# Routing tables of a mixture of experts: 16-bit one-hot tables, one comparison for the ranks, and gathers ahead of the block tables

## The chip, the cores and the metric

The kernel runs on one core of one Trainium2 chip. The metric is the time of one execution on the device in microseconds (us), lower is better. Its engines are TensorE (PE, matrix products), VectorE (DVE), ScalarE (ACT), GpSimd (POOL) and SyncE (SP), which issues most transfers; transfers run on 16 shared DMA engines.

## The reference

Two transformer layers over x of shape (32, 64, 256), float32, that is N = 2048 tokens of D = 256:

```python
x = x + _L0_attn_ref(_L0_cond_ref(x, ...), ...)          # per-subject linear, rotary attention
x = x + _L0_ffn_ref(_L0_cond2_ref(x, itok_B_0_2, ...), ...)
x = x + _L1_attn_ref(_L1_cond_ref(x, itok_B_0_7, ...), ...)   # LoRA FFN, attention
x = x + _L1_ffn_ref(_L1_cond2_ref(x, itok_B_0_8, ...), ...)   # adapter, low-rank linear
```

The change lies in `_L0_ffn_ref`, a mixture of 8 experts of which each token takes 4:

```python
logits = x @ router_weight.T + router_bias
topk_logits, topk_idx = jax.lax.top_k(logits, TOP_K)      # TOP_K = 4
topk_w = jax.nn.softmax(topk_logits, axis=-1)
combine = zeros((N, E)).at[arange(N)[:, None], topk_idx].set(topk_w)
gate, up = split(einsum('nd,ejd->nej', x, gate_up_proj) + gate_up_proj_bias, 2)
act = (clip(up, -7, 7) + 1) * min(gate, 7) * sigmoid(1.702 * min(gate, 7))
y = einsum('ned,ne->nd', einsum('nei,edi->ned', act, down_proj) + down_proj_bias, combine)
```

## The kernel before, in words

`build_program` runs the stages one after the other, each a block of five instruction streams, one per engine. A block ends when all five engines have left it; only then does the next begin. The stages are `attention0`, `gated_ffn`, `mix`, `route`, `experts`, `lora_ffn`, `attention1` and `adapter_ffn`. The order within a stream is written by hand, and semaphores order the streams against each other. No scheduler moves anything.

`mix` (L984) weighs the gated outputs, stores the tokens' rows to `m_rows` in device memory (SyncE, eight stores of 256 tokens from the buffers `row`, L1038), and makes the router's logits `lg` of [128, 16, 8]: token t * 128 + p lies in partition p, tile t (PAIRS = 16 tiles), for 8 experts (L1150). Behind the row stores SyncE loads the split weights of experts 1 and 2 into the `ring` (3 MB each, L974) and six small biases into `ringb` (L980, L981), and then waits for the row stores to land. `mix` also makes the constants: `num` (0 to 127 along the columns), `tri`, `late` (tile number - 16) and others.

`route` (L1154) sorts the tokens by expert into blocks of 128 rows. NBK = 71 blocks can occur.

- Ranks: two comparisons of every expert with every other (`is_gt`, and `is_equal` times a triangle for ties), their sum and a reduction over 8, in f32 over 1,024 columns (L1251 to L1255). A token takes the experts of rank under 4.
- A prefix sum on TensorE gives each token its place at its expert; counts give blocks per expert, running ends `cum`, and for each of the 4 ranks the slot of each token, split into a block number `hf` and a row in the block `lf` (L1263 to L1278).
- Four rounds, k = 0 to 3, turn the slots into a table of token indices. VectorE makes H (`m_blockhot`, is the block number b? [128, 16 tiles, 71] f32, L1282) and L (`m_lowhot`, is the row r? [128, 16 tiles, 128] bf16, L1285). ScalarE writes H times the partition number into one half of R (`m_blockval`, L1240), GpSimd H times `late` into the other (L1230). TensorE adds 16 products of L and R, one per tile, into a PSUM bank (L1220). Buffers are double, so round k waits for the products of round k-2. In round 0 VectorE also finishes the softmax weights `cb` (L1289 to L1292), which SyncE stores beside the rows in `m_rows` (L1200).
- Then VectorE makes the block tables: `past`, `hot` (which expert is block b's, for 128 partitions), and on one partition `after`, `slot_of` and `end`, read by TensorE and SyncE as register values (L1293 to L1301), and last the indices `ids` (L1303 to L1306).

`experts` (L1309) goes through the 71 blocks. GpSimd gathers 128 rows by index (`gather`, L1420, three ahead), TensorE transposes them, ScalarE and VectorE split them in high and low parts (`x_hi`, `x_lo`), TensorE makes gate and up (`gate_up`, L1370 and the helper `mm3` at L725 to L727) and the down product, and GpSimd adds the result to `m_sums`. At its start VectorE writes `x_one` and TensorE loads two table values (`expert_of`, L1358, L1359).

## Time and profile before

| | |
|---|---|
| time, median of 3 runs | 1660.55 us (1658.51 to 1662.86) |
| the profiled execution: its time / its span | 1661.82 / 1660.0 us |
| busy in the span: PE, PEld | 1498.7 us (90%), 1336.0 us (80%) |
| DVE, ACT, POOL | 963.3 us (58%), 673.2 us (41%), 744.4 us (45%) |
| `route`, first VectorE instruction to last | 806.83 to 846.55 us |
| `experts`, first expert product | 852.84 us |
| TensorE's granted clock, mean | 0.941 of full speed |

The shares are means over stages with different limits. TensorE is busy for 90% of the span, but in the 50 us around `route` it is nearly idle; what the change is worth is read from the time line of that stretch. In the rows, a time line gives the start in us from the span's start, the duration in us, engine, line and operation, what is written and read, and in brackets how long the engine had been idle and what ended it. "SPq" is SyncE issuing a transfer, "xN" a count.

### The profile page before, as it was taken

The page shows a single profiled execution, that of the slowest core. Times are in us where ns is not written, and L with a number is a line of the kernel's source. Part 1 is how long each engine was busy: PE and PEld are TensorE (multiplying, and loading weights), DVE is VectorE, ACT ScalarE, POOL GpSimd, SP SyncE. Part 2 cuts the span into 40 slices and gives each one's busy share as a digit, 9 for nine tenths or more (in the row PEclk, how much of TensorE's full clock was granted, in tenths as well). Part 3 has the DMA queues.
Part 4 walks back from the last instruction along what each step waited for, and adds up shares of the span by engine and source line. Part 5 has one row for each costly group of instructions (what it writes and reads, how often), then busy time and mean ns, then how long its engine had stood idle before and what let it go on. Part 6 is the DMA issues. An engine that isn't in the chain of part 4 may idle for free. (4 is left out here: it accounts for less than half of the span.)

```text
span 1660.0 us, 31227 instructions
## 1 busy us (share of the span) xinstructions
PE 1498.7 (90%) x10778; PEld 1336.0 (80%) x10778; DVE 963.3 (58%) x1700; ACT 673.2 (41%) x1389; POOL 744.4 (45%) x558
## 2 busy tenths in 40 slices
PE   5899999996999999997459999999995999999987
PEld 4799999996999889997448888888884788777776
DVE  5544444442888885435767776777774322276635
ACT  3355555554666663333123333333332311133354
POOL 3444445554777771101247666776773300022123
PEclk9899999997999999997569999999997799999978
DMA  6233334445544440002503444444335100031001
GB/s 216 71 129 117 118 128 141 140 163 208 189 153 153 153 170 22 2 2 86 199 17 50 124 124 121 119 84 93 51 50 140 44 1 0 4 75 37 2 8 45
DMA packets 98932, 155.49 MB, mean 94 GB/s; under 512 B 20657, under 2 KB 70466, under 8 KB 97758
## 3 DMA queue, kind: packets, MB, share of 16 engines
q1 hardware_dynamic: 85150, 134.58, 23.7%
q0 software_dynamic: 13632, 18.91, 7.1%
q8 instruction: 94, 1.54, 0.4%
q14 instruction: 56, 0.46, 0.1%
HBM read 112.28 MB, written 41.18 MB: 92 GB/s over the span
## 5 line engine op out<-in xcount | busy, mean ns | idle before, releaser
L1432 POOL DMA_INDIRECT m_sums<-x_y,m_ids x71 | 114.6, 1613 | 54.2 <-issue 19.2
L1427 POOL TENSOR_TENSOR x_af<-x_gu,x_sg 128x512 f32<-128x512 f32 x71 | 96.6, 1360 | 68.9 <-DVE x_gu L1506 59.9
L914 DVE TENSOR_TENSOR hl<-hf,hh 128x256 fp32r<-128x256 f32 x152 | 126.4, 832 | 0.2 <-ACT hh L883 0.2
L380 POOL TENSOR_TENSOR e_lo<-e_raw,e_hi 128x512 fp32r<-128x512 f32 x48 | 60.5, 1284 | 145.4 <-ACT e_hi L600 145.4
L948 DVE TENSOR_TENSOR hf<-bank,ge 128x256 f32<-128x256 f32 x152 | 63.9, 421 | 105.0 <-ACT ge L890 103.3
L1450 ACT ACTIVATE x_hi<-bank 128x256 fp32r<-128x256 f32 x71 | 27.3, 384 | 232.2 <-PE bank L1382 232.2
L890 ACT ACTIVATE ge<-bank 128x256 f32<-128x256 f32 x152 | 58.4, 384 | 151.5 <-PE bank L727 151.3
L358 POOL TENSOR_TENSOR qk<-rc,rs 128x512 f32<-128x512 f32 x64 | 81.1, 1278 | 69.8 <-DVE rs L665 68.6
L725 PE MATMUL bank<-ring,x_hi 128*128 x284 | 112.1, 395 | 0.0
L727 PE MATMUL bank<-ring,x_lo 128*128 x284 | 111.8, 394 | 0.0
L726 PE MATMUL bank<-ring,x_hi 128*128 x284 | 111.0, 391 | 0.0
L725 PE MATMUL bank<-xgh,w0h 128*128 128x256 f32 x304 | 87.7, 289 | 19.3 <-DVE xgl L961 11.9
L725 PE MATMUL bank<-hh,w2h 128*128 128x256 f32 x304 | 88.1, 290 | 6.4 <-DVE hl L914 5.0
L1499 DVE TENSOR_TENSOR x_picked<-x_rows,m_hot 128x8 f32<-128x8 f32 x71 | 70.4, 992 | 31.8 <-ACT x_y L1466 31.8
L1486 DVE TENSOR_SCALAR x_ga<-bank 128x512 f32<-128x512 f32 x71 | 49.1, 691 | 67.1 <-PE bank L727 67.1
L727 PE MATMUL bank<-xgh,w0l 128*128 128x256 f32 x304 | 86.5, 285 | 0.0
L726 PE MATMUL bank<-xgl,w0h 128*128 128x256 f32 x304 | 86.5, 284 | 0.0
L725 PE MATMUL bank<-xgh,w1h 128*128 128x256 f32 x304 | 86.4, 284 | 0.0
L726 PE MATMUL bank<-xgl,w1h 128*128 128x256 f32 x304 | 86.3, 284 | 0.0
L727 PE MATMUL bank<-xgh,w1l 128*128 128x256 f32 x304 | 86.2, 284 | 0.0
L726 PE MATMUL bank<-hl,w2h 128*128 128x256 f32 x304 | 86.0, 283 | 0.0
L727 PE MATMUL bank<-hh,w2l 128*128 128x256 f32 x304 | 85.9, 283 | 0.0
(381 smaller groups left out, 4789.1 us busy)
## 6 DMA issues: line engine op xcount, KB each, us to landing
ring<-m_split SPq DMA_DIRECT2D x8, 3072.0 KB
m_split<-e_hi SPq DMA_DIRECT2D x48, 256.0 KB, 3.4
m_split<-e_lo SPq DMA_DIRECT2D x48, 256.0 KB, 3.8
w0s<-in_c_Wi SPq DMA_DIRECT2D x11, 1024.0 KB, 7.5
w1s<-in_c_Wi SPq DMA_DIRECT2D x11, 1024.0 KB, 7.5
w2s<-in_c_Wo SPq DMA_DIRECT2D x11, 1024.0 KB, 5.6
wsub<-in_c_wT SPq DMA_DIRECT2D x32, 256.0 KB, 3.3
e_raw<-in_m_guT SPq DMA_DIRECT2D x32, 256.0 KB, 4.4
```

The source lines that it names most:

```text
L358: pool.tensor_tensor(qk[:, ch * 512:(ch + 1) * 512], rc[ch % 2][:, :], rs[ch % 2][:, :], ALU.add).then_inc(a_add, 1)
L380: pool.tensor_tensor(e_lo[n % 3][:, :], e_raw[n % 3][:, :], e_hi[n % 3][:, :].bitcast(F32), ALU.subtract).then_inc(e_los, 1)
L725: pe.matmul(out, w[0], x[0], start=start, stop=False)
L726: pe.matmul(out, w[0], x[1], start=False, stop=False)
L727: return pe.matmul(out, w[1], x[0], start=False, stop=stop)
L890: act.activation(ge[f % 2][:, :], banks[f % 2][:, 0:SW], ACT.Gelu_apprx_tanh).then_inc(b_ge, 1)
L914: dve.tensor_tensor(hl[m % LAG][:, :], hf[m % 2][:, :], hh[m % LAG][:, :].bitcast(F32), ALU.subtract).then_inc(b_hl, 1)
L948: dve.tensor_tensor(hf[f % 2][:, :], banks[2 + f % 2][:, 0:SW], ge[f % 2][:, :], ALU.mult).then_inc(b_hf, 1)
L1427: pool.tensor_tensor(af[b % 2][:, :], gu[b % 2][:, :], sg[b % 2][:, :], ALU.mult).then_inc(x_a, 1)
L1432: pool.indirect_dma_start(scr[3], bass.IndirectOffsetOnAxis(ap=ids[:, b:b + 1], axis=0), y[b % 2][:, :], None, bounds_check=N + P - 1, com ...
L1486: dve.tensor_scalar(ga[b % 2][:, :], banks[2 * (b % 2)][:, :], LIMIT, None, ALU.min)
L1499: dve.tensor_tensor(wp[b % 2][:, :], xg[b % 4][:, D:], hot[:, b, :], ALU.mult).then_inc(x_pick, 1)
```

## The change

It rewrites the routing and moves work across the two boundaries around it.

- Ranks from one comparison: `over` = is j's logit above e's, times a triangle j > e or j < e, in bf16; summed along one axis (`lost`) and along the other (`won`), and rank = lost + e - won.
- `num` is copied by ScalarE in `mix` into two bf16 tables repeated per tile (`lowx`, `blkx`). H, L, R, `hf`, `lf`, `late` and `tri` are bf16, and in H, L and R the tile is the innermost index, so that all inputs of VectorE run along consecutive 2-byte elements. TensorE's products now read L and R at a step of 16 elements.
- The `late` half of R moves from GpSimd to VectorE.
- The ring and bias loads move from the end of `mix` to the start of `route`, biases first; the waits for the row stores and for the store of `cb` move from SyncE to GpSimd, which issues the first three gathers in `route` as soon as `ids` is written.
- `ids` comes before the block tables and takes three instructions, not four. `past` in `route` is made for one partition only, and `past` and `hot` for 128 partitions move to the start of `experts`. `row`, `xg` and some semaphores get a longer life.

```diff
@@ mix @@
-                load_ring(sp, scr, 1, ring, m_ring)
-                load_ring(sp, scr, 2, ring, m_ring)
-                sp.wait_ge(g_bias_out, 64)
-                sp.wait_ge(g_bias_zero, 1)
-                for e in range(RING):
-                    load_ring_bias(sp, scr, e, ringb, m_ring)
-                for k in range(4):
-                    sp.wait_ge(g_out[k], 16 * (U // 4))
...
+                act.wait_ge(g_const, 1)
+                act.activation(lowx[:, :, :], bcast(num[:, :], 2, PAIRS), ACT.Copy)
+                act.activation(blkx[:, :, :], bcast(num[:, 0:NBK], 2, PAIRS), ACT.Copy)
...
@@ route @@
-        L = [sb(f"m_lowhot{k}", [P, PAIRS, P], BF16) for k in range(2)]
-        H = [sb(f"m_blockhot{k}", [P, PAIRS, NBK]) for k in range(2)]
-        R = [sb(f"m_blockval{k}", [P, PAIRS, 2, NBK], BF16) for k in range(2)]
+        L = [sb(f"m_lowhot{k}", [P, P, PAIRS], BF16) for k in range(2)]
+        H = [sb(f"m_blockhot{k}", [P, NBK, PAIRS], BF16) for k in range(2)]
+        R = [sb(f"m_blockval{k}", [P, 2, NBK, PAIRS], BF16) for k in range(2)]
...
             def _(sp):
+                sp.wait_ge(b_out[0], 64)
+                sp.wait_ge(b_out[1], 1)
+                for e in range(RING):
+                    load_ring_bias(sp, scr, e, ringb, m_ring)
+                load_ring(sp, scr, 1, ring, m_ring)
+                load_ring(sp, scr, 2, ring, m_ring)
                 sp.wait_ge(r_cb, 1)
                 sp.dma_start(scr[2][0:N, D:].rearrange("(t p) e -> p t e", p=P), cb[:, :, :]).then_inc(m_cb, 16)
-                sp.wait_ge(m_cb, 16)
...
-                        mm = pe.matmul(banks[2][:, 0:2 * NBK], L[k % 2][:, t, :], R[k % 2][:, t, :, :].rearrange("p a b -> p (a b)"),
+                        mm = pe.matmul(banks[2][:, 0:2 * NBK], L[k % 2][:, :, t], R[k % 2][:, :, :, t].rearrange("p a b -> p (a b)"),
...
-                for k in range(TOP_K):
-                    pool.wait_ge(r_hot, k + 1)
-                    wait(pool, r_tab, k - 1)
-                    pool.tensor_tensor(R[k % 2][:, :, 1, :], H[k % 2][:, :, :], bcast(late[:, :], 2, NBK),
-                                       ALU.mult).then_inc(r_tile, 1)
+                for k in range(4):
+                    pool.wait_ge(g_out[k], 16 * (PAIRS // 8))
+                pool.wait_ge(m_cb, 16)
+                pool.wait_ge(r_done, 1)
+                for b in range(3):
+                    gather_rows(pool, scr, ids, xg, x_rows, b)
...
-                dve.tensor_tensor(cmp[0][:, :, :, :], bcast(lg[:, :, :], 2, EM), bcast(lg[:, :, :], 3, EM), ALU.is_gt)
-                then(dve.tensor_tensor(cmp[1][:, :, :, :], bcast(lg[:, :, :], 2, EM), bcast(lg[:, :, :], 3, EM), ALU.is_equal))
-                then(dve.tensor_tensor(cmp[1][:, :, :, :], cmp[1][:, :, :, :], bcast(tri[:, :, :], 1, PAIRS), ALU.mult))
-                then(dve.tensor_tensor(cmp[0][:, :, :, :], cmp[0][:, :, :, :], cmp[1][:, :, :, :], ALU.add))
-                then(dve.tensor_reduce(rank[:, :, :], cmp[0][:, :, :, :], AX.X, ALU.add))
+                then(dve.tensor_tensor(over[:, :, :, :], bcast(lg[:, :, :], 2, EM), bcast(lg[:, :, :], 3, EM), ALU.is_gt))
+                then(dve.tensor_tensor(over[:, :, :, :], over[:, :, :, :], bcast(tri[:, :, :], 1, PAIRS), ALU.mult))
+                dve.tensor_reduce(lost[:, :, :], over[:, :, :, :], AX.X, ALU.add)
+                then(dve.tensor_reduce(won[:, :, :], over[:, :, :, :].rearrange("p t e j -> p t j e"), AX.X, ALU.add))
+                then(dve.tensor_tensor(lost[:, :, :], lost[:, :, :], bcast(num[:, 0:EM], 1, PAIRS), ALU.add))
+                then(dve.tensor_tensor(rank[:, :, :], lost[:, :, :], won[:, :, :], ALU.subtract))
...
                 for k in range(TOP_K):
                     wait(dve, r_row, k - 1)
-                    wait(dve, r_tile, k - 1)
-                    dve.tensor_tensor(H[k % 2][:, :, :], bcast(hf[:, k, :], 2, NBK), bcast(blk, 1, PAIRS),
+                    dve.tensor_tensor(H[k % 2][:, :, :], bcast(hf[:, k, :], 1, NBK), blkx[:, :, :],
                                       ALU.is_equal).then_inc(r_hot, 1)
                     wait(dve, r_tab, k - 1)
-                    dve.tensor_tensor(L[k % 2][:, :, :], bcast(lf[:, k, :], 2, P), bcast(low, 1, PAIRS),
+                    dve.tensor_tensor(L[k % 2][:, :, :], bcast(lf[:, k, :], 1, P), lowx[:, :, :],
                                       ALU.is_equal).then_inc(r_low, 1)
+                    dve.wait_ge(r_hot, k + 1)
+                    dve.tensor_tensor(R[k % 2][:, 1, :, :], H[k % 2][:, :, :], bcast(late[:, :], 1, NBK),
+                                      ALU.mult).then_inc(r_tile, 1)
...
@@ experts @@
+                dve.tensor_tensor(past[:, :, :], bcast(cum[:, :], 1, NBK), bcast(consts[0][:, 0:NBK], 2, EM), ALU.is_le).then_inc(x_past, 1)
+                dve.wait_ge(x_past, 1)
+                dve.tensor_tensor(hot[:, :, 1:EM], past[:, :, 0:EM - 1], past[:, :, 1:EM], ALU.subtract)
+                dve.tensor_scalar(hot[:, :, 0:1], past[:, :, 0:1], -1.0, 1.0, ALU.mult, ALU.add).then_inc(x_past, 1)
+                dve.wait_ge(x_past, 2)
```

VectorE, from the last round of `route` to its first `x_lo` in `experts`, before the change (`m_lowhot` is L, `m_blockval` is R):

```order
L1285 TENSOR_TENSOR m_lowhot<-m_lf,m_num 128x2048
L1293 TENSOR_TENSOR m_past<-m_cum,m_num 128x568
L1294 TENSOR_TENSOR m_hot<-m_past 128x71x7
L1295 TENSOR_SCALAR m_hot<-m_past 128x71
L1296 TENSOR_REDUCE m_num_of<-m_past 1x71
L1297 TENSOR_TENSOR m_past<-m_past,m_delta 1x71x7
L1298 TENSOR_REDUCE m_ps<-m_past 1x71
...
L1304 TENSOR_SCALAR m_idf<-bank 128x71
L1305 TENSOR_TENSOR m_idf<-m_idf,bank 128x71
L1306 TENSOR_TENSOR m_ids<-m_idf,m_empty 128x71
```

The same place on VectorE now:

```order
L1292 TENSOR_TENSOR m_lowhot<-m_lf,m_low_numbers 128x2048
L1295 TENSOR_TENSOR m_blockval<-m_blockhot,m_late 128x1136
L1304 TENSOR_SCALAR m_empty<-bank,cols 128x71
L1305 SCALAR_TENSOR_TENSOR m_idf<-bank,m_empty 128x71
L1306 SCALAR_TENSOR_TENSOR m_ids<-bank,m_idf 128x71
L1307 TENSOR_TENSOR m_past<-m_cum,m_num 1x568
L1308 TENSOR_REDUCE m_num_of<-m_past 1x71
...
L1490 TENSOR_SCALAR x_one<-cols 128x128
L1491 TENSOR_TENSOR x_past<-m_cum,m_num 128x568
L1493 TENSOR_TENSOR m_hot<-x_past 128x71x7
L1494 TENSOR_SCALAR m_hot<-x_past 128x71
```

The indices `m_ids` went ahead of the tables, a half of R came to VectorE, and `past` and `hot` for 128 partitions went behind the boundary (the branch) into `experts`.

SyncE, from the row stores at the end of `mix` to the store of `cb` in `route`, before:

```order
L1038 DMA m_rows<-row 128x2x256 x8
L974 DMA ring<-m_split 128x6144 x2
L980 DMA ringb<-m_split_bias 2x1024
L981 DMA ringb<-m_split_down_bias 2x256
...
L1024 UNCONDITIONAL_BRANCH
L1197 UNCONDITIONAL_BRANCH
L1200 DMA m_rows<-cb 128x16x8
```

And now:

```order
L1042 DMA m_rows<-row 128x2x256 x8
L1028 UNCONDITIONAL_BRANCH
L1198 UNCONDITIONAL_BRANCH
L986 DMA ringb<-m_split_bias 2x1024
L987 DMA ringb<-m_split_down_bias 2x256
...
L980 DMA ring<-m_split 128x6144 x2
L1207 DMA m_rows<-cb 128x16x8
```

All eight loads went behind the boundary (the two branches) and stand ahead of the store of `cb`, the biases first.

## Rows read from the trace of the kernel before

**Rows 1.** Time line of SyncE and VectorE where `mix` ends and `route` begins.

```profile
803.25 0.96 SPq L974 DMA_DIRECT2D ring<-m_split  x2
...
805.91 0.30 SPq L981 DMA_DIRECT2D ringb<-m_split_down_bias  x1
...
803.80 0.29 DVE L1150 TENSOR_TENSOR lg<-bank,rb 128x128 f32<-128x128 f32 x1 [8.38 <-PE bank L1079]
...
806.83 1.23 DVE L1251 TENSOR_TENSOR m_cmp<-lg 128x1024 f32<-128x1024 f32 x1 [2.74 <-PEq L1024]
```

**Rows 2.** Time line of VectorE, the ranks and the small chain.

```profile
809.23 1.22 DVE L1253 TENSOR_TENSOR m_cmp<-m_cmp,m_tri 128x1024 f32<-128x1024 f32 x1
...
811.74 1.22 DVE L1255 TENSOR_REDUCE rank<-m_cmp 128x128 f32<-128x1024 f32 x1
...
813.00 0.23 DVE L1256 TENSOR_SCALAR selb<-rank 128x128 bf16<-128x128 f32 x1
...
815.11 0.29 DVE L1264 TENSOR_TENSOR m_many<-m_cnt,m_hund 128x128 f32<-128x128 f32 x1
```

**Rows 3.** Time line of the rounds: VectorE, ScalarE, GpSimd, and the last products.

```profile
819.22 1.34 DVE L1282 TENSOR_TENSOR m_blockhot<-m_hf,m_num 128x1136 f32<-128x1136 f32 x1
...
820.48 2.29 DVE L1285 TENSOR_TENSOR m_lowhot<-m_lf,m_num 128x2048 bf16<-128x2048 f32 x1
...
820.59 1.26 ACT L1240 ACTIVATE m_blockval<-m_blockhot,cols 128x1136 bf16<-128x1136 f32 x1 [6.37 <-DVE m_blockhot L1282]
...
820.64 4.07 POOL L1230 TENSOR_TENSOR m_blockval<-m_blockhot,m_late 128x1136 bf16<-128x1136 f32 x1 [13.64 <-DVE m_blockhot L1282]
...
822.68 2.18 DVE L1289 TENSOR_TENSOR cb<-cb,sel 128x128 f32<-128x128 f32 x1
...
825.71 1.33 DVE L1282 TENSOR_TENSOR m_blockhot<-m_hf,m_num 128x1136 f32<-128x1136 f32 x1
...
829.16 3.23 DVE L1282 TENSOR_TENSOR m_blockhot<-m_hf,m_num 128x1136 f32<-128x1136 f32 x1
...
842.02 2.05 PE L1220 MATMUL bank<-m_blockval,m_lowhot 128*128 128x142 bf16 x16 [3.29 <-POOL m_blockval L1230]
```

**Rows 4.** Time line of VectorE, block tables and indices.

```profile
843.93 0.66 DVE L1297 TENSOR_TENSOR m_past<-m_past,m_delta 1x497 f32<-1x497 f32 x1
...
845.61 0.27 DVE L1303 TENSOR_SCALAR m_empty<-bank,cols 128x71 f32<-128x71 f32 x1
...
846.32 0.23 DVE L1306 TENSOR_TENSOR m_ids<-m_idf,m_empty 128x71 int32<-128x71 f32 x1
```

**Rows 5.** Time line where `experts` begins: VectorE, GpSimd, TensorE.

```profile
846.87 0.23 DVE L1480 TENSOR_SCALAR x_one<-cols 128x128 fp32r<-128x128 f32 x1 [0.32 <-PEq L1196]
...
847.97 1.27 POOL L1420 DMA_INDIRECT x_rows<-m_rows,m_ids  x1 [6.09 <-issue]
...
850.87 1.01 POOL L1420 DMA_INDIRECT x_rows<-m_rows,m_ids  x1 [0.30 <-issue]
...
851.13 0.69 PE L1382 MATMUL bank<-ident,x_rows 128*128 128x128 f32 x2 [7.05 <-DMA x_rows<-m_rows,m_ids]
...
852.84 0.79 PE L1370 MATMUL bank<-ringb,x_one 128*128 x1 [1.02 <-DVE x_lo L1493]
```

**Rows 6.** Stretch: us, then PE, PEld, DVE, ACT, POOL busy; PEclk, DMA share, GB/s.

```profile
803.20:820.00 16.80, 2.01 (x35) 1.85 (x34) 12.44 (x27) 0.31 (x1) 0.20 (x1) 0.50 0.97 389
```

**Rows 7.** Time line of `mix`: ScalarE's exponential, VectorE's copy at a step.

```profile
777.49 0.26 ACT L1097 ACTIVATE z<-z 128x64 f32<-128x64 f32 x1 [4.24 <-DVE z L1133]
...
769.09 0.23 DVE L1107 COPY gi<-eo 128x64 f32<-128x64 f32 x1 [0.82 <-PEq L102]
```

**Rows 8.** Line L1342, SyncE's load of a table value: ns min/median/max.

```profile
L1342 SPq TENSOR_LOAD <-m_end x5: 427/438/455, 847.1 to 1081.1; - x5
L1342 SPq FUSED_REGOPS  x5: 147/152/155, 847.5 to 1081.6; - x5
L1342 SPq SEQ_ASSERT  x5: 18/18/18, 847.8 to 1081.8; - x5
```

More of the change, by code:

```diff
@@ L151, in build_program @@
+                g_out = [sem(f"g_rows_out{k}") for k in range(4)]
+                b_out = [sem("g_expert_bias_out"), sem("g_expert_bias_zeroed")]
                 m_ring = [sem(f"m_ring{k}_in") for k in range(RING)]
-                mix(nc, io, banks, sb, sem, xT, eo, sT, lg, ident, cols, scr, ring, ringb, m_ring, consts, g_w, g_in)
+                mix(nc, io, banks, sb, sem, xT, eo, sT, lg, ident, cols, scr, ring, ringb, m_ring, consts, row, g_out, b_out, g_w, g_in)
+            xg = [sb(f"x_rows{k}", [P, D + EM], F32, c) for k in range(4)]
@@ L154, in build_program @@
+            x_rows = [sem(f"x_rows_in{k}") for k in range(4)]
             zT = sb("zT", [P, KT, N], F32, c0, "right")
             acc = zT[:, :, :].rearrange("p k n -> p (k n)").rearrange("p (t d) -> p t d", d=D)
-            route(nc, io, banks, sb, sem, lg, cols, scr, tables, consts, sem("m_weights_out"))
+            route(nc, io, banks, sb, sem, lg, cols, scr, tables, consts, ring, ringb, m_ring, sem("m_weights_out"), g_out, b_out, xg, x_rows)
             z_in = [sem(f"z_in{t}") for t in range(NTB)]
-            experts(nc, io, banks, sb, sem, xT, ident, cols, scr, ring, ringb, m_ring, tables, acc, z_in)
+            experts(nc, io, banks, sb, sem, xT, ident, cols, scr, ring, ringb, m_ring, tables, consts, acc, z_in, xg, x_rows)
@@ L981, in load_ring_bias, with mix @@
     sp.dma_start(ringb[0:2, k, 2 * IM:].bitcast(F32), scr[4][:, e, :]).then_inc(m_ring[k], 16)
[L984 removed]
+def mix(nc, io, banks, sb0, sem, xT, eo, sT, lg, ident, cols, scr, ring, ringb, m_ring, consts, row, g_out, b_out, g_w, g_in):
     with ExitStack() as c:
@@ L997, in mix @@
         ew = [sb(f"ew{k}", [P, TB]) for k in range(2)]
-        row = [sb(f"row{k}", [P, 2, D]) for k in range(4)]
         wrap = sb("m_wrap", [P, EM])
@@ L1151, in _, with route @@
                                   bcast(rb[:, :], 1, PAIRS), ALU.add).then_inc(g_done, 1)
-def route(nc, io, banks, sb0, sem, lg, cols, scr, tables, consts, m_cb):
-    ids, after, slot_of, end, hot = tables
+def route(nc, io, banks, sb0, sem, lg, cols, scr, tables, consts, ring, ringb, m_ring, m_cb, g_out, b_out, xg, x_rows):
+    ids, after, slot_of, end, hot, cum = tables
     with ExitStack() as c:
@@ L1159, in sb @@
             return sb0(name, shape, dt, c)
-        num, upper, tri, late, hund, delta = consts
-        low, blk, kk = num[:, :], num[:, 0:NBK], num[:, 0:TOP_K]
+        num, upper, tri, tril, late, hund, delta, lowx, blkx = consts
+        blk, kk = num[:, 0:NBK], num[:, 0:TOP_K]
         ones = sb("m_ones", [P, P], BF16)
-        cmp = [sb(f"m_cmp{k}", [P, PAIRS, EM, EM]) for k in range(2)]
+        over = sb("m_over", [P, PAIRS, EM, EM], BF16)
+        won = sb("m_won", [P, PAIRS, EM])
+        lost = sb("m_lost", [P, PAIRS, EM])
         rank = sb("rank", [P, PAIRS, EM])
@@ L1316, in experts @@
         one = sb("x_one", [P, P], F32R)
-        xg = [sb(f"x_rows{k}", [P, D + EM]) for k in range(4)]
         wp = [sb(f"x_picked{k}", [P, EM]) for k in range(2)]
@@ L1331, in experts @@
         x_pick, x_wt = sem("x_weight_picked"), sem("x_weight")
-        x_rows = [sem(f"x_rows_in{k}") for k in range(4)]
+        past = sb("x_past", [P, NBK, EM])
+        x_past = sem("x_blocks_past")
         def on(b):
@@ L1433, in add @@
                                             bounds_check=N + P - 1, compute_op=ALU.add).then_inc(x_z, 16)
-                for b in range(3):
-                    gather(b)
                 for i in range(NBK + 2):
```

61 lines of the change are left out of this document (30 added, 31 removed).

## The prediction

> **What bounds the kernel now.** I read the time line of each engine around the routing first, because the change touches nothing else. Between the last product of the gating (`mix`) and the first expert product at 852.84 us, TensorE has almost nothing to do: the kernel waits for a chain on VectorE. Four stretches of it matter, and the reader can follow each in the rows. (1) The logits are ready at 804.09, but `route` starts at 806.83: SyncE first issues two ring loads and six bias loads, the last ending at 806.21, and a block ends only when every engine has left it [rows 1]. (2) Five passes of 1,024 columns give the ranks at 813.00 [rows 2]. (3) The small chain from there ends at 819.22 with the first of four rounds of one-hot tables; the indices are done at 846.55 [rows 3, 4]. (4) From there to the first expert product it is 6.3 us more [rows 5]. TensorE runs at 0.50 of its clock (1.2 GHz) all through [rows 6]. The experts behind are a chain of equal blocks, so what the prologue saves moves the end by the same amount.
>
> In the rounds VectorE is not alone at fault. A round is 1.3 us for H and 2.3 for L, but GpSimd needs 4.07 for its half of R, and while it runs a VectorE instruction on two inputs stands still: H takes 3.23 instead of 1.33, and the 128-column product of `cb` takes 2.18 where such a product otherwise takes 0.29 [rows 2, 3]. So GpSimd both paces the rounds and stretches VectorE.
>
> **The change part by part.** *End of the gating.* The eight loads leave `mix`. SyncE's last row store is issued by 803.2, so the last to arrive is VectorE at 804.09. The boundary before the experts took 0.32 us after VectorE's last instruction [rows 4, 5]; I take 804.4 for the start of `route`, 2.4 earlier (2.1 if it takes the 0.6 seen behind SyncE). The two new ScalarE copies (1,136 and 2,048 columns: 1.26 from the row for R, and some 2.1 at the same rate, 3.4 together) go where ScalarE sat idle for 4.24 before the exponential; they cost nothing, and 0 to 0.5 if slower [rows 3, 7].
>
> *The loads in their new place.* Biases first (1.9 us of issuing), then rings: the 6.3 MB start at about 806.4 instead of 803.3. They moved at 389 GB/s and took about 17 us [rows 6], so they end near 823. The store of `cb`, now issued about 819.5 on the same queue, stands behind them and lands near 826. GpSimd waits for it, and for the row stores, before the first gather; with indices at 830 there are 4 us of slack.
>
> *Ranks.* Before: 806.83 to 813.00, 6.17. After: comparison 1.26; product with the 16-bit triangle; two sums over 1,024 columns, 1.15 and 1.25; two operations on 128 columns at 0.33 each [rows 2]. The product is the first instruction whose operands are all of two bytes. No row has such a two-input instruction, so it is bounded: 1.26 if it goes at a column per cycle as every f32 one does, 0.7 if two bytes an element let two through (512 columns' worth; 497 took 0.66 [rows 4]). I take the lower end, here and below. The row that speaks for it is the copy into `gi`: 64 f32 columns read at a step took 0.23, as a two-input one of that kind would, while a one-input pass of 128 takes barely as long as that (`selb`, 0.23, beside 0.29 with two inputs) [rows 2, 7]: the engine does have a double rate where its ports allow. Sum 5.04, so 1.1 saved. The second sum reads at a step of 8 elements; 0 to 0.7 more. One added wait behind `cum` costs 0.1. First round starts at 804.4 + 5.04 + 6.32 = 815.8 (before 819.22).
>
> *Rounds.* Per round VectorE now makes H (1,136), L (2,048) and its own half of R (1,136), all two-byte with the tile innermost. Half the columns: 568 take some 0.73, 1,024 take 1.22; overlapped by 0.08 each as in the rows, that is 0.67 + 1.14 + 0.67 = 2.5. At a column per cycle it is 1.25 + 2.2 + 1.25 = 4.7. GpSimd's 4.07 and its stall of VectorE are gone; ScalarE's 1.26 lies beside L. The four steps on `cb` stay in round 0 and shrink from 3.0 to 1.15, since 2.18 becomes 0.32. Four rounds: 10.0 + 1.15 = 11.2. Behind the last R come 16 products, 2.05 [rows 3], 0.15 of hand-over, and three instead of four index steps, 0.8 (four took 0.94 [rows 4]). 14.2 in all against 27.3: indices at 830.0, 16.5 earlier.
>
> The Trainium skill ("VectorE: DVE Perf Modes", section on the perf-mode tier table) gives a two-input instruction on 2,048 bf16 columns 1,224 ns and on f32 2,293. By it the sum is the one taken here; without it each round is 2.2 longer. No run here shows it yet.
>
> *The stepped operands of TensorE.* Each of the 64 products now reads both operands with 16 elements between columns. No product of the trace does that. Bounds: nothing, since at 1.2 GHz a column has 0.83 ns and the 16 products of a round need only 2.05 of its 2.5 us; or double, 4.1, in which case TensorE paces the rounds. A gain is excluded, as columns and count are the same. The nearest row, the stepped `gi` copy, shows VectorE at its single rate, no worse; so I take nothing.
>
> *Gathers first, tables later.* Before: block starts about 846.8, three gathers issued until 851.88, the first landed and transposed at 851.13 [rows 5]. Now GpSimd starts them at 830.0 in `route`; by the same durations the first has landed at 834.3, but GpSimd leaves the block only after the third, at 835.1. The one-partition tables (0.7 for `past`, three of 0.7, three small: 3.3) run beside that and end at 833.4; if gathers hold VectorE up as GpSimd's R did, 1 to 2 later, still about hidden. So the experts start at 835.5. What is late next: TensorE's two loads of table values, formerly hidden behind the gather. SyncE's cost 0.44 + 0.15 + 0.02 each [rows 8]; two are 1.3. VectorE's `past` and `hot` for 128 partitions (0.73 + 0.68 + 0.23 behind `x_one`, 1.7) end in their shadow. Then transposes, hi and lo as before, 1.7. First expert product at 838.5, that is 8.5 behind the indices instead of 6.3: 2.2 given back.
>
> **Sum.** -2.4 (boundary) -1.0 (ranks, less the added wait) -13.1 (rounds and indices) +2.2 (start of the experts) = -14.3. The profiled execution took 1661.8 (span 1660.0 and 1.8 around it), 1.3 over the median of 1660.55. 1661.8 - 14.3 = 1647.5 against that one, 1646.2 against the median; I say 1646.5.
>
> **Rivals.** (a) *TensorE pays for the step.* If a product takes 0.256 instead of 0.128, a round of TensorE is 4.1: the chain is 2.6 + 4 x 4.1 and ends 4.9 later than taken: 1651.4. For: 32 bytes between columns; against: the half clock leaves it time. The Trainium skill ("Advanced Engine Details and Errata", section SBUF Cachelines) says a read that goes to another 16-byte line each time pays a penalty; that is this rival, and it speaks against this layout. Chance 0.16.
>
> (b) *VectorE does not double.* Four rounds of 4.7 and 0.5 in the ranks: 9.3 back, 1655.8. For: no row shows it for two inputs. Chance 0.07.
>
> (c) *Slower.* The same place as (a), priced higher: the gain of 14.3 is used up when the 16 products take 6.3 instead of 2.05, 0.39 us each, three times as long. At four times, 8.2 a round, the chain is 2.6 + 32.8 = 35.4 against 13.4, 22 lost: 1668. Against: nothing in the trace loses more than its double rate on a stepped read. Chance 0.04.
>
> (d) *GpSimd's gathers do not hold the block.* If the queue passes the end of the block while descriptors are being made, the experts start at 833.8 and the first product is at 836.8: 1644.8. Chance 0.10.
>
> (e) *The store of `cb` comes late.* If the rings move at half their rate beside the bias loads, they end at 840, `cb` at 843, and 13 of the 14 are lost. It is the price if the 4 us of slack go; against it, these loads ran at 389 GB/s with the same engines busy. Chance 0.03: about 1659.
>
> **How the numbers follow.** The forecast itself has 0.60, with a spread of some 2 us from the runs (1658.5 to 1662.9) and from the bounds of small terms. About 5 us (0.3%) is what a measurement can tell from no change. Faster by more: forecast, (a), (d) and a part of (b), 0.91; within: the rest of (b), (e), 0.05; slower: (c), 0.04. The range takes in (d) and (a): 1642 to 1653.
>
> **What would show it.** In the changed kernel: `route` starting about 0.3 behind the logits; H at 0.75, L at 1.2, R at 0.75 (1.33, 2.3, 1.33 would be (b)); 16 products per round in 2.05 or 4.1 (a, c); the first gather's end and the start of the experts right behind the third (or before it, d); the wait of the first gather ended by the indices, not by the store of `cb` (e); first expert product 8.5 behind the indices. It is wrong if the experts' blocks themselves change their pace, which nothing in the change asks for.

## The result, and the profile after

| | before | after |
|---|---|---|
| time, median of 20 runs each | 1662.0 us (1658.51 to 1665.29) | 1657.08 us (1652.43 to 1661.49) |
| ratio, with its 95% interval | | 0.9971 [0.9964, 0.9978] |
| span of the profiled execution | 1660.0 us | 1655.2 us |
| logits ready to first expert product | 48.75 us | 44.22 us |
| TensorE's granted clock, mean | 0.941 | 0.941 |

The change saves 4.9 us, 0.29%. The forecast was a saving of 14.3, to 1646.5, and the measured time lies outside its range of 1642 to 1653. The third and fourth rows of the table place what was gained. From the logits to the first expert product the changed kernel is 4.5 us shorter. The profiled spans differ by 4.8, but that is not the same gain: in the changed kernel's trace the logits happen to be ready 0.9 earlier (803.21, against 804.09), and the first expert block is 0.6 longer (end of this section); 4.5 + 0.9 - 0.6 is the 4.8. The 0.9 is not the change's: it is there, at 0.8, before `mix` reaches the new copies, and over the traces of this document the end of the logits lies anywhere from 802.67 to 805.60. So the times of the traces are compared by their distance from the end of the logits (L1150).

The time line of VectorE and SyncE at the boundary and in the ranks, of the changed kernel:

```profile
803.55 0.25 SPq L986 DMA_DIRECT2D ringb<-m_split_bias  x1
...
805.33 0.82 SPq L980 DMA_DIRECT2D ring<-m_split  x2
...
802.92 0.29 DVE L1150 TENSOR_TENSOR lg<-bank,rb 128x128 f32<-128x128 f32 x1 [8.37 <-PE bank L1075]
803.54 1.23 DVE L1258 TENSOR_TENSOR m_over<-lg 128x1024 bf16<-128x1024 f32 x1 [0.32 <-PEq L1028]
804.80 0.69 DVE L1259 TENSOR_TENSOR m_over<-m_over,m_tri 128x1024 bf16<-128x1024 bf16 x1
805.52 1.22 DVE L1260 TENSOR_REDUCE m_lost<-m_over 128x128 f32<-128x1024 bf16 x1
806.66 1.90 DVE L1261 TENSOR_REDUCE m_won<-m_over 128x128 f32<-128x1024 bf16 x1
```

Against [rows 1], the 2.74 of waiting at the boundary have become 0.32. Against [rows 2], the product with the triangle takes 0.69 where a pass over 1,024 columns took 1.22: it runs at the double rate. The two sums read the same 1,024 columns; the one that reads them in order takes 1.22, the one that steps by 8 elements (16 bytes) takes 1.90.

The rounds, on VectorE and then TensorE. The first three rows are the tables H, L and R of round 0, the fourth is L of the last round:

```profile
815.59 0.75 DVE L1289 TENSOR_TENSOR m_blockhot<-m_hf,m_block_numbers 128x1136 bf16<-128x1136 bf16 x1
816.26 1.22 DVE L1292 TENSOR_TENSOR m_lowhot<-m_lf,m_low_numbers 128x2048 bf16<-128x2048 bf16 x1
817.40 0.74 DVE L1295 TENSOR_TENSOR m_blockval<-m_blockhot,m_late 128x1136 bf16<-128x1136 bf16 x1
...
826.92 1.23 DVE L1292 TENSOR_TENSOR m_lowhot<-m_lf,m_low_numbers 128x2048 bf16<-128x2048 bf16 x1 [1.67 <-PE bank L1226]
...
835.37 0.29 DVE L1304 TENSOR_SCALAR m_empty<-bank,cols 128x71 f32<-128x71 f32 x1 [6.56 <-PE bank L1226]
...
835.96 0.23 DVE L1306 SCALAR_TENSOR_TENSOR m_ids<-bank,m_idf 128x71 int32<-128x71 f32 x1
...
818.28 17.05 PE L1226 MATMUL bank<-m_blockval,m_lowhot 128*128 128x142 bf16 x64 [7.15 <-DVE m_blockval L1295]
```

The tables cost what was forecast: 0.75, 1.22 and 0.74, against 1.34 and 2.29 and GpSimd's 4.07 in [rows 3]. But VectorE now waits for TensorE in round 3 (1.67), and behind the last table for 6.56. The row of TensorE says why. It is no longer four groups of 16 products in 2.05 us with idle time between them, but all 64 in one piece of 17.05 us, 0.266 each instead of 0.128. A time line joins instructions that follow each other with no gap or a very small one: a count of 64 where four times 16 are programmed, with the other engines waiting for it, is the sign of an engine that has become the bound. The line's own view (columns: ns min/median/max, then us of the first and last start) agrees:

```profile
L1226 PEld LDWEIGHTS bank<-m_blockval,m_lowhot x64: 142/147/182, 818.3 to 834.6; 128*128 128x128 bf16 x64
L1226 PE MATMUL bank<-m_blockval,m_lowhot x64: 436/445/452, 818.3 to 834.9; 128*128 128x142 bf16 x64
```

A matmul's record is longer than its pitch because neighbours overlap, so the record (0.445) is for comparison only and the pitch (17.05 / 64) is the price. The records of the products were 0.323 in the kernel before, those of the weights 0.151. The weights stay at 0.147, which points to the other operand, the moving one; the runs below test it.

The start of the experts, time lines of GpSimd, VectorE and TensorE:

```profile
837.20 1.27 POOL L1318 DMA_INDIRECT x_rows<-m_rows,m_ids  x1 [33.50 <-DVE m_ids L1306]
...
840.10 1.01 POOL L1318 DMA_INDIRECT x_rows<-m_rows,m_ids  x1 [0.30 <-issue]
...
839.17 0.15 DVE L1313 TENSOR_SCALAR m_end<-m_cum 1x8 int32<-1x8 f32 x1
843.70 0.23 DVE L1490 TENSOR_SCALAR x_one<-cols 128x128 fp32r<-128x128 f32 x1 [4.38 <-PEq L1197]
...
845.64 0.69 PE L1395 MATMUL bank<-ident,x_rows 128*128 128x128 f32 x2 [10.31 <-issue]
...
847.43 0.79 PE L1383 MATMUL bank<-ringb,x_one 128*128 x1 [1.10 <-DVE x_lo L1508]
```

The indices are done at 836.19, the last table at 839.32, the last gather is issued at 841.11, and yet the next block starts at 843.6. What the engines do at the end of the block `route` is listed in the view of line L1197 (a DRAIN is an engine waiting for its own work; the first number is its length in ns):

```profile
L1197 POOLq DRAIN  x1: 5077/5077/5077, 838.0 to 838.0; - x1
L1197 DVEq DRAIN  x1: 381/381/381, 839.0 to 839.0; - x1
...
L1197 DVEq EVENT_SEMAPHORE  x1: 21/21/21, 843.6 to 843.6; - x1
```

GpSimd's ends at 843.1, 2.0 us behind the issue of the third gather.

The experts themselves: the first product of the second expert block, before and then after. Behind it the pace is the same in both: ten blocks in, VectorE's `x_lo` is 4.84 us earlier in the changed kernel, as the second block's first product is 4.85 earlier.

```profile
859.37 0.50 PE L1370 MATMUL bank<-ringb,x_one 128*128 x1 [1.02 <-DVE x_lo L1493]
```

```profile
854.52 0.49 PE L1383 MATMUL bank<-ringb,x_one 128*128 x1 [1.02 <-DVE x_lo L1508]
```

From the first block's first product [rows 5] that is 6.53 before and 7.09 after. The first block starts at half the clock, and it ends the sooner the earlier the clock rises (rows in the last section); here it lost 0.6, and 4.0 of the 4.5 are left. Neither sum nor rivals had this term. The medians differ by 4.9, with an interval of 3.7 to 6.0, which holds the 4.0.

### The profile page after: what moved, and what is told of

Read it like the earlier page. It is cut to its first block and busy times, and to the rows that moved or that the text cites. A ratio compares the mean times of both kernels' runs of the same rounds, so it can differ in the third digit from the quotient of the medians.

```text
span 1655.2 us, 31227 instructions
## 1 busy us (share of the span) xinstructions
PE 1509.2 (91%) x10778; PEld 1338.9 (81%) x10778; DVE 956.8 (58%) x1706; ACT 675.8 (41%) x1391; POOL 727.6 (44%) x554
## 5 line engine op out<-in xcount | busy, mean ns | idle before, releaser
L1318 POOL DMA_INDIRECT x_rows<-m_rows,m_ids x71 | 77.3, 1088 | 45.2 <-DVE m_ids L1306 33.5
L1514 DVE TENSOR_TENSOR x_picked<-x_rows,m_hot 128x8 f32<-128x8 f32 x71 | 74.8, 1053 | 31.3 <-ACT x_y L1476 31.3
```

The source lines that it names most:

```text
L1318: pool.indirect_dma_start(xg[b % 4][:, :], None, scr[2], bass.IndirectOffsetOnAxis(ap=ids[:, b:b + 1], axis=0), bounds_check=N + P - 1).th ...
L1514: dve.tensor_tensor(wp[b % 2][:, :], xg[b % 4][:, D:], hot[:, b, :], ALU.mult).then_inc(x_pick, 1)
```

## The experiments

Two theories were on the table after the result. *The operand's step*: TensorE pays for reading its moving operand R with 32 bytes between columns; that is the bigger part. *The start of the experts*: the gathers moved into `route` hold its end. All kernels are changed from the kernel after, except where said.

### The step of the products' operands

`step2` keeps 2-byte tables and VectorE's rate, but puts two tiles innermost instead of 16, so that columns lie 4 bytes apart:

```diff
-        L = [sb(f"m_lowhot{k}", [P, P, PAIRS], BF16) for k in range(2)]
-        R = [sb(f"m_blockval{k}", [P, 2, NBK, PAIRS], BF16) for k in range(2)]
+        L = [sb(f"m_lowhot{k}", [P, PAIRS // GL, P, GL], BF16) for k in range(2)]
+        R = [sb(f"m_blockval{k}", [P, PAIRS // GR, 2, NBK, GR], BF16) for k in range(2)]
```

with GL = GR = 2, and H and the tables of numbers likewise.

> The changed kernel with one edit: in L, H and R only two tiles lie innermost, not 16, so TensorE's products read both operands at a step of 2 elements (4 bytes) instead of 16 (32 bytes); VectorE still reads and writes runs of two-byte elements. In the changed kernel the 64 products took 17.05 us without a gap, 0.266 each, against 0.128 before. Theory (the step costs): products back to 0.128 each, 2.05 for 16, hidden under VectorE's round of 2.5; the last product ends about 13.4 us behind the start of the first H instead of 19.7, and the kernel is some 6 us faster than the changed one, about 1651 where that takes 1657. Rival (something else slows them, such as VectorE writing the tables at the same time, or the products queueing without idle time): products stay at 0.266 and the time stays. A second rival: with runs of only two elements VectorE loses its double rate; then H takes 1.3 instead of 0.75, L 2.2 instead of 1.2, and the gain falls to nothing or less.

Measured: 1650.52 us (1648.4 to 1655.17, 6 runs), ratio to before 0.9941 [0.9925, 0.9956]. TensorE's time line:

```profile
818.63 2.05 PE L1227 MATMUL bank<-m_blockval,m_lowhot 128*128 128x142 bf16 x16 [7.16 <-DVE m_blockval L1296]
822.22 2.05 PE L1227 MATMUL bank<-m_blockval,m_lowhot 128*128 128x142 bf16 x16 [1.54 <-DVE m_blockval L1296]
824.68 1.88 PE L1227 MATMUL bank<-m_blockval,m_lowhot 128*128 128x142 bf16 x16 [0.40 <-DVE m_blockval L1296]
827.13 1.22 PE L1227 MATMUL bank<-m_blockval,m_lowhot 128*128 128x142 bf16 x16 [0.58 <-DVE m_blockval L1296]
```

The groups are four again, each waiting for VectorE, at the old 2.05. The first expert product comes 36.8 behind the logits, 7.4 earlier than in the changed kernel, and the time falls by 6.6. From the first H to the last product it takes 12.41, where some 13.4 was expected. VectorE's tables are unchanged, so its double rate does not need the 16 tiles. The last two groups are shorter than 2.05 because TensorE's clock rose, on which more below; that, and not the step, gives 0.8 of the 7.4.

Which operand is it? `l16r2` leaves L (the stationary operand, loaded as weights) at a step of 16 elements and puts R at 2; `l2r16` is its mirror.

```diff
-GL, GR = 2, 2
+GL, GR = 16, 2
```

> The changed kernel with R and H in pairs of tiles (the moving operand read at a step of 2 elements), while L, the stationary one, keeps its step of 16. Theory (the moving operand's step costs, since the durations of the weight loads, 147 ns against 151 before, did not rise while those of the products went from 323 to 445): 0.13 per product, 2.1 for 16. Rival (the stationary operand's step costs): 0.266 stays. If both cost, something between.

> The changed kernel with L in groups of 2 tiles (its operand at a step of 2 elements) while R keeps its step of 16: the mirror of the run with L at 16 and R at 2. Theory (the moving operand R alone pays): 64 products in one piece of some 17.0 us, 0.266 each, first expert product 44 behind the logits' end, span about 1655. Rival (the price needs both operands at 16 elements, since either run with R at a small step had it gone): 4 groups of 2.05 to 2.1, product at 37, span about 1648.

One execution each. The first row is `l16r2`'s last group, and the second fence is `l2r16`'s only one:

```profile
826.44 2.09 PE L1227 MATMUL bank<-m_blockval,m_lowhot 128*128 128x142 bf16 x16 [0.37 <-DVE m_blockval L1296]
```

```profile
817.89 16.67 PE L1227 MATMUL bank<-m_blockval,m_lowhot 128*128 128x142 bf16 x64 [7.16 <-DVE m_blockval L1296]
```

It is the moving operand that pays: 0.131 per product with only L stepped, 0.260 with only R stepped. The stationary one adds a few thousandths of a us at most (0.131 against 0.128, 0.266 against 0.260). First expert product 37.7 and 43.8 behind the logits; single times of 1649.02 and 1653.18. The second is lower than its trace accounts for, 3.9 below the changed kernel's median with 0.4 of it ahead of the experts, but single executions of these kernels spread over several us, and so here and in the next two runs the rows decide, not the time.

From which step does it cost? R in groups of 8 tiles (16 bytes between columns) and of 4 (8 bytes), L at 16:

> The changed kernel with eight tiles innermost in R and H, so that the moving operand of the products is read at a step of 8 elements (16 bytes); L keeps 16. Step 2 gave 2.09 us for 16 products, step 16 gave 4.26. Theory (what costs is that each element lies in another 16-byte piece of memory): the full price already at 16 bytes, 4.2 to 4.3. Rival (the price grows with the distance): 3.1 or so. Second rival (the price begins beyond 16 bytes): 2.1.

> The same with four tiles innermost in R and H: the moving operand is read at a step of 4 elements (8 bytes), two columns in each 16-byte piece. Theory (another 16-byte piece for each element is what costs): no price, 2.1 us for 16 products. Rival (the price grows with the distance): 2.4 to 2.7. Second rival (every step wider than one 4-byte word costs): 4.2.

`l16r8`, then `l16r4`:

```profile
818.48 16.76 PE L1227 MATMUL bank<-m_blockval,m_lowhot 128*128 128x142 bf16 x64 [7.16 <-DVE m_blockval L1296]
```

```profile
817.74 2.32 PE L1227 MATMUL bank<-m_blockval,m_lowhot 128*128 128x142 bf16 x16 [7.16 <-DVE m_blockval L1296]
821.34 7.22 PE L1227 MATMUL bank<-m_blockval,m_lowhot 128*128 128x142 bf16 x48 [1.28 <-DVE m_blockval L1296]
```

At 16 bytes the price is as full as at 32: 0.262 per product. At 8 bytes a small one is left, 2.32 / 16 = 0.145 against the 0.131 of 4 bytes. (The row of 48 gives 0.150, but in it are three groups of 2.32 and two waits of 0.13 for VectorE's R, short enough for the time line to join them.) The theory had expected no price there and its rival 2.4 to 2.7 for the group of 16; 2.32 is neither. Single times: 1654.34 and 1648.63. These quotients count the last product's record in full, which weighs more in a group of 16 than in one of 64; from start to start a product takes 0.115 in the kernel before and at 4 bytes, 0.134 at 8, 0.259 at 16 and 0.264 at 32, a little more than double. So the price is not in proportion to the step; nearly all of it appears between 8 and 16 bytes. The Trainium skill ("Advanced Engine Details and Errata", section SBUF Cachelines) states lines of 16 bytes of which each needs at least two hits to hide the memory's latency. The runs agree with it on where the large price begins: at 8 bytes two columns share such a line, at 16 none do (0.145 against 0.262). What 8 bytes cost over 4 has no explanation here, and no run tests the lines themselves apart from the distance.

### The start of the experts

`gathers_back` puts the first three gathers back at the start of GpSimd's stream in `experts`:

```diff
@@ route @@
-                pool.wait_ge(r_done, 1)
-                for b in range(3):
-                    gather_rows(pool, scr, ids, xg, x_rows, b)
@@ experts @@
+                for b in range(3):
+                    gather(b)
```

> The changed kernel with the three first gathers moved back to the start of the experts' block; the indices still come first and the waits for the stores stay in the routing. In the changed kernel the experts' block began 7.5 us behind the indices (836.19 to 843.70), while VectorE's tables were done 3.1 behind them. Theory (GpSimd's drain at the block's end, 838.0 to 843.1 in the trace, waits until the gathers have been made and have landed, and holds everybody): without gathers in the block the experts begin 0.3 behind VectorE's tables, 3.5 behind the indices; the first gather is then transposed 4.3 later and the first expert product is about 9.5 behind the indices instead of 11.2: 1.8 us faster than the changed kernel. Rival (the gathers' early start is worth its cost, the late start has another cause): the block begins as late as now and the gather comes on top, 2 to 4 us slower.

Measured: 1656.52 (1653.64 to 1659.05, 10 runs), ratio 0.9968 [0.9956, 0.9979], which is not told apart from the changed kernel's 0.9971. In the trace the block starts 3.4 behind the indices instead of 7.5 (3.5 expected), and the first product comes 10.0 behind them instead of 11.2 (9.5 expected). The 0.5 lies in the first gather: TensorE has its rows 4.0 after the gather's start, against 3.2 in the kernel before [rows 5]; why is open. So moving the gathers forward was no gain, and by the trace 1.2 us of loss: in `experts` they run beside TensorE's loads of the table values, in `route` they come before them. The times can't confirm a difference of 1.2.

`no_drain` leaves the gathers in `route` and takes away GpSimd's wait at the end of that block. TensorE still waits for each gather's own semaphore (`x_rows`) before it reads the rows:

```diff
-        with nc.Block() as block:
+        with nc.Block(no_gpsimd_drain=True) as block:
```

> The changed kernel with one edit: the routing block ends without the drain on GpSimd; gathers stay in the routing. Theory (the drain holds the block): the experts begin 0.3 behind the last of VectorE's tables, or right behind the third gather's instruction if the queue is held by that (4.9 behind the indices), not 7.5; TensorE's two table loads follow (1.9), the first gather has long landed, and the first expert product is 7.2 to 8.7 behind the indices instead of 11.2: 2.5 to 4 us faster than the changed kernel. Rival (something else, such as TensorE's or SyncE's stream, holds the block): nothing moves.

Measured: 1653.95 (1652.07 to 1656.68, 6 runs), ratio 0.9959 [0.9944, 0.9973]. The interval overlaps that of the changed kernel, and so the trace decides: the first product is 40.5 behind the logits, 3.7 earlier than in the changed kernel, and 7.5 behind the indices (7.2 to 8.7 expected). What ends VectorE's wait now, and TensorE's:

```profile
840.09 0.23 DVE L1490 TENSOR_SCALAR x_one<-cols 128x128 fp32r<-128x128 f32 x1 [0.68 <-PEq L1197]
...
842.04 0.69 PE L1395 MATMUL bank<-ident,x_rows 128*128 128x128 f32 x2 [6.62 <-issue]
```

The block ends right behind the last one-partition table (839.41 there), and TensorE is then held by its two loads of table values, 1.95 us, not by data.

What does GpSimd wait for: its own issuing, a fixed time, or the rows? `one_gather` leaves one gather in `route` and two behind the boundary.

```diff
-                for b in range(3):
+                for b in range(1):
                     gather_rows(pool, scr, ids, xg, x_rows, b)
```

> The changed kernel with only the first gather in route; the other two are back at the start of GpSimd's stream in experts. It asks what GpSimd waits for at the end of route's block. Theory (until the last gather's rows have landed): in the kernel before, the first gather's rows were transposed 1.9 us after its issue ended, so here the wait ends 1.27 + 1.9 behind the gather's start, 4.2 behind the indices; the tables (3.1 behind) no longer matter, x_one follows at 4.8 behind the indices (changed kernel: 7.5) and the first expert product at 8.5 (changed kernel: 11.2). Time 1657.1 - 2.7 = 1654.4. Rival (the wait is a fixed 5.1 us behind the start of the first transfer, whatever is queued): x_one stays 7.5 behind the indices, the product at 11.2, time 1657. Second rival (the two gathers now behind the boundary come late for the second and third block and give the 2.7 back): product at 8.5 but the time stays at 1657.

Measured: 1654.05 (1652.46 to 1654.27, 4 runs), ratio 0.9955 [0.9939, 0.9972]. The drain in the view of the block's end, and the gather in GpSimd's time line:

```profile
L1197 POOLq DRAIN  x1: 3400/3400/3400, 836.7 to 836.7; - x1
...
836.98 1.27 POOL L1318 DMA_INDIRECT x_rows<-m_rows,m_ids  x1 [33.48 <-DVE m_ids L1306]
```

It ends at 840.1, 1.9 behind the issue of that one gather, as it ended 2.0 behind the third one in the changed kernel. `x_one` starts 4.5 behind the indices (4.8 expected), the first product comes 8.2 behind them (8.5 expected), and the time is no higher than with three gathers and no drain, so the two late gathers are not seen to give anything back. In the kernel before the first gather's rows were in use 1.9 behind its issue as well [rows 5]. The transfers' own records say the same: in the changed kernel a gather lands 2.8 to 3.1 after its start, so the third, started at 840.10, lands between 842.9 and 843.2, and GpSimd leaves at 843.1. So the wait covers the transfer itself: GpSimd leaves the block when the last gathered rows have landed.

### The other terms

`loads_back` puts the ring and bias loads back at the end of `mix`, ring first (they leave `route` again, which is not shown).

```diff
@@ mix @@
+                load_ring(sp, scr, 1, ring, m_ring)
+                load_ring(sp, scr, 2, ring, m_ring)
+                sp.wait_ge(g_bias_out, 64)
+                sp.wait_ge(g_bias_zero, 1)
+                for e in range(RING):
+                    load_ring_bias(sp, scr, e, ringb, m_ring)
```

> The changed kernel with the two ring loads and six bias loads back at the end of mix, ring first, as before; the wait for the row stores stays with GpSimd in route. It tests the first term of the prediction alone. Theory (SyncE's issuing holds the boundary): in the kernel before the last load was issued 2.12 behind the logits' end and VectorE started another 0.62 later, so route starts 2.7 behind the logits instead of 0.33, and the first expert product 44.2 + 2.4 = 46.6 behind them; time 1659.5. Rival (what held the boundary before was SyncE's wait for the row stores to land, which does not come back here): route starts 0.3 to 0.9 behind the logits, product at 44.2 to 44.8, time 1657 to 1657.7.

```profile
808.17 1.22 DVE L1258 TENSOR_TENSOR m_over<-lg 128x1024 bf16<-128x1024 f32 x1 [2.56 <-PEq L1028]
```

The wait at the boundary is back, 2.56, and the first product comes 46.5 behind the logits (46.6 expected). Time 1660.14 (1656.28 to 1662.08, 10 runs), ratio 0.9992 [0.9982, 1.0001], not told apart from the kernel before. So SyncE's issuing, and not the row stores, held the boundary, and this term alone was half of what the change brought.

`before_dve` is the kernel *before* with one thing changed: the `late` half of R is made by VectorE, in f32, and GpSimd makes none.

```diff
-                    pool.tensor_tensor(R[k % 2][:, :, 1, :], H[k % 2][:, :, :], bcast(late[:, :], 2, NBK),
-                                       ALU.mult).then_inc(r_tile, 1)
...
+                    dve.wait_ge(r_hot, k + 1)
+                    dve.tensor_tensor(R[k % 2][:, :, 1, :], H[k % 2][:, :, :], bcast(late[:, :], 2, NBK),
+                                      ALU.mult).then_inc(r_tile, 1)
```

> The kernel before with one part of the change alone: the late half of R is made by VectorE, in f32 as the other tables, and not by GpSimd. It splits the gain of the rounds, which ran from 819.22 to 844.07, 24.85 us, before, and 12.4 in step2. Theory (GpSimd's pace and its hold on VectorE cost about a fifth, the double rate of two-byte operands the rest): a round is 1.25 + 2.2 + 1.25 = 4.7, four and the cb steps 20, and with the last products 22.2, so 2.6 us faster than before. Rival (GpSimd was the whole trouble and VectorE's instructions get much shorter without it): 18 or less.

One execution: 1659.6. From the first H to the last product it takes 22.25 (22.2 expected; 24.85 before). Every H takes 1.34 and every L 2.29 there, and no H is stretched to the 3.23 of [rows 3]. So GpSimd did slow VectorE down, and taking it out gives 2.6 us of the rounds. The 16-bit tables with the tile innermost add 2.5 to that in the changed kernel (19.74), where the forecast (13.35) had 8.9 for them: the other 6.4 went to TensorE.

`best` puts together what helped: `step2`, `no_drain`, and the second sum of the ranks as three additions of halves, two of them with 16-bit results:

```diff
-                then(dve.tensor_reduce(won[:, :, :], over[:, :, :, :].rearrange("p t e j -> p t j e"), AX.X, ALU.add))
+                then(dve.tensor_tensor(half[:, :, :, :], over[:, :, 0:4, :], over[:, :, 4:8, :], ALU.add))
+                then(dve.tensor_tensor(half[:, :, 0:2, :], half[:, :, 0:2, :], half[:, :, 2:4, :], ALU.add))
+                then(dve.tensor_tensor(won[:, :, :], half[:, :, 0, :], half[:, :, 1, :], ALU.add))
```

> Three edits to the changed kernel together: two tiles innermost (as step2), no drain on GpSimd at the end of the routing (as no_drain), and the second sum of the ranks, whose reads lie 8 elements apart (1.90 us against 1.22 for the first), made of three additions of halves in bf16 (512, 256 and 128 columns: 0.42 + 0.28 + 0.22 and hand-overs, about 1.0). Theory (the three costs lie one behind the other on the same chain): the gains add, 6.7 (first expert product behind the logits' end: 44.2 in the changed kernel, 36.8 in step2) + 3.6 (no_drain: 40.5) + 0.9, so the first expert product comes about 32.4 behind the logits and the kernel takes some 1646.5, where the changed one takes 1657. Rival (with the table products short, something else ends last, the store of cb, which lands near 824, or the first gather): the gain of no_drain shrinks to 1 or 2 and the time stays near 1649.

Measured: 1646.65 (1644.05 to 1649.54, 5 runs), ratio 0.9909 [0.9892, 0.9927]. VectorE's additions and TensorE's first expert product:

```profile
808.23 0.42 DVE L1263 TENSOR_TENSOR m_half<-m_over 128x512 bf16<-128x512 bf16 x1
808.68 0.29 DVE L1264 TENSOR_TENSOR m_half<-m_half 128x256 bf16<-128x256 bf16 x1
809.01 0.29 DVE L1265 TENSOR_TENSOR m_won<-m_half 128x128 f32<-128x128 bf16 x1
...
837.17 0.79 PE L1387 MATMUL bank<-ringb,x_one 128*128 x1 [1.10 <-DVE x_lo L1512]
```

From the start of the first addition to the start of what follows the third it is 1.10, where with the stepped sum it was 1.93. The first expert product is 32.4 behind the logits (32.4 expected), 16.4 us earlier than before. This version is faster than both kernels: by 0.9% than before, by 10.4 us in the medians than the changed one.

## Why the prediction was wrong, point by point

From the end of the logits to the first expert product the forecast was 48.75 - 14.3 = 34.5, and 44.2 came: 9.8 too few saved. (The forecast of the time itself, 1646.5, also started from a median of three runs, 1660.55, that lies 1.5 below the median of twenty.) The sum, stretch by stretch, from the traces:

| stretch | forecast | measured | missed |
|---|---|---|---|
| logits' end to start of `route` | 0.3 | 0.33 | 0 |
| start of `route` to first H | 11.4 | 12.05 | 0.7 |
| first H to end of the products | 13.4 | 19.74 | 6.4 |
| products' end to indices | 0.8 | 0.86 | 0 |
| indices to first expert product | 8.5 | 11.24 | 2.7 |

**Right: the end of the gating.** `route` starts 0.33 behind the logits; with the loads put back it starts 2.57 behind. ScalarE's copies took 1.89 and 1.13 and were hidden: ScalarE's wait ahead of the exponential shrank from 4.24 [rows 7] to 1.36.

**Right: VectorE's rates, and GpSimd's part.** 0.69 for the product over 1,024 columns (0.7 taken), 0.75 and 1.22 for the tables (0.73 and 1.22 taken). Rival (b) is out. The Trainium skill ("VectorE: DVE Perf Modes", section on the perf-mode tier table), whose figure of 1,224 ns for 2,048 bf16 columns stood in the prediction, agrees with the 1.22 measured here. GpSimd's hold on VectorE was real, as the run on the kernel before showed.

**Right: the store of `cb`.** It was issued at 819.3, and GpSimd's first gather was released by the indices [33.50 <-DVE m_ids], not by it. Rival (e) is out.

**Failed: "so I take nothing" for TensorE's stepped operands.** This is the step that lost the prediction; rival (a), held at 0.16, is what happened. Instead of nothing, a product costs 0.266 for 0.128, and the 16 of a round 4.26 for 2.05, more than the 2.5 VectorE needs. The argument was that the nearest row, a stepped read on VectorE, ran at its single rate and "no worse". But the 64 stepped columns took 0.23 there, as long as the 128 columns of `selb` in order [rows 2, 7], so a row this short can't show what a step costs per column, and a row of VectorE says nothing of how TensorE reads. The other reason, that the half clock leaves time for the step, was not supported by any row either, and the slow read showed at that clock. The rival's size was also off. Its own chain, 2.6 + 4 x 4.1, ends 5.6 behind the 13.4 of the forecast and not 4.9 as the text had it, and the rest of the 6.4 is the price of 4.26 for 4.1.

**Failed: "GpSimd leaves the block only after the third".** It leaves when the third one's rows have landed, 2.0 later. 0.2 more came from the boundary (0.62 for 0.4) and 0.6 from TensorE's two loads of table values, 1.94 instead of the 1.3 that SyncE's loads had suggested; the other two parts, 4.92 for the gathers and 1.79 for transposes and halves, came 0.2 short and 0.1 over. Rival (d) went the wrong way: the queue does not pass the end of the block early, but late.

**Mis-sized: the second sum of the ranks.** "0 to 0.7 more" was its bound and 1.25 the value taken; 1.90 is nearly the upper end. Here too a stepped read cost more than the value taken, and the two misses have one root: I gave a strided access its best case twice.

**Left out: the first expert block.** "It is wrong if the experts' blocks themselves change their pace, which nothing in the change asks for": the first block did, 7.09 for 6.53, and took 0.6 of the gain with it. The blocks behind it did not.

The chance of 0.91 for faster by over 0.3% also fell: a ratio of 0.9971 is a gain of 0.29%, and its interval, 0.22% to 0.36%, lies on both sides of that bound. That a part of the gain would vanish behind another engine was thought of, but the misses add up: 6.4 and 2.7 lie on the same chain.

## What to carry to other kernels

When a layout is changed so that one engine reads along memory, look at who reads it next: a moving operand of TensorE had its columns 4 bytes apart here for nothing, but at 16 bytes the products took twice as long, and two tiles innermost gave VectorE all that sixteen did. Work that is moved ahead of a barrier counts until it has landed, not until it is issued. And where a term has bounds "nothing" and "double" and no row of the same engine between them, the forecast should not take an end of it without pricing what the other end does to the bound.

## What the runs showed of the hardware that was not expected

TensorE's clock rose inside the routing of the faster kernels. By stretch, for `step2` (columns as in [rows 6]; the clock is the figure ahead of the last two):

```profile
816.00:824.00 8.00, 3.83 (x32) 3.59 (x32) 7.90 (x13) 3.71 (x3) 0.00 (x0) 0.50 0.87 315
824.00:828.00 4.00, 3.02 (x33) 2.61 (x31) 2.99 (x4) 1.26 (x2) 0.00 (x0) 0.72 0.00 0
828.00:832.00 4.00, 0.35 (x6) 0.16 (x3) 3.40 (x8) 0.00 (x0) 1.47 (x2) 0.70 0.00 0
832.00:836.00 4.00, 0.00 (x0) 0.00 (x0) 0.35 (x3) 0.00 (x0) 1.84 (x2) 0.50 0.36 101
...
840.00:844.00 4.00, 3.60 (x10) 2.89 (x11) 0.25 (x1) 0.00 (x0) 0.00 (x0) 0.59 0.00 0
```

And for the changed kernel:

```profile
824.00:828.00 4.00, 4.00 (x17) 2.21 (x15) 2.33 (x3) 1.03 (x2) 0.00 (x0) 0.50 0.00 0
828.00:832.00 4.00, 4.00 (x17) 2.22 (x16) 0.81 (x2) 0.23 (x1) 0.00 (x0) 0.50 0.00 0
...
848.00:852.00 4.00, 4.00 (x11) 3.11 (x10) 0.00 (x0) 0.00 (x0) 0.00 (x0) 0.50 0.00 0
852.00:856.00 4.00, 2.98 (x13) 2.23 (x12) 2.59 (x6) 2.30 (x3) 0.00 (x0) 0.93 0.00 0
```

`step2` was at the lower level (0.50 is 1.2 GHz) up to 824, rose in the middle of the products, and was back at 0.50 from 832. Products went from 2.05 to 1.22 a group of 16. `best` did the same. In the changed kernel TensorE was busy without a gap for 17 us and stayed at 0.50, and in `l16r2`, with four groups of 2.09 at nearly the same times as `step2`, it stayed at 0.50 too. What made the difference between them these runs don't settle. In the routing it is worth little, at most the last group's 0.8 us, since VectorE paces the rounds and the clock was back at 0.50 by the first expert product. What it costs is seen in the first expert block. `step2`'s begins at 840.40 and its clock is up in the stretch that ends at 844 (0.59 in the mean); the changed kernel's begins at 847.43 and is still at 0.50 up to 852. That first block takes from 6.05 us (`step2`, `best` 6.06) over 6.53 (before) and 7.09 (after) to 7.56 (`before_dve`), for the same instructions. So a saving ahead of this block can grow or shrink by a us, and the rows of the saved instructions don't show it.
